# One program for two stages: feed turns inside the last attention half, score pieces from slot 15, other slots for weight units

## What was changed

- Both stages are in one block. `attend` and `feed` return one function for each engine; `feed`'s give a `turn(n)`, which `turns` calls among the slots of the last half: turn -5 at slot 14, -4 at slot 28, -3 at slot 40. Turn -2 comes before the last half's final denominators, and the rest after them.
- In place of the end of a block stand waits (`ready`) for what each first use in `feed` needs.
- In the last half all pieces take PSUM bank 0 of the three; the two others, and the memory of the even halves, are `feed`'s. The four transposes of the output projection's weight go from slots 4 to 7 to slots 1 to 4, and the load of the first hidden rows from slot 12 to 6.
- Score pieces begin at slot 15 instead of 19.
- The units' maxima and scaled rows come at slots 30 to 44 of a half, before at 15 to 34. The third unit of a half is rounded at slot 12, before at 16.

```diff
-    FIRST_SCORES = 19
+    FIRST_SCORES = 15
-    FIRST_AT = [{"load": 9, "max": 15, "bar": 24}, {"load": 10, "max": 16, "bar": 29},
-                {"load": 15, "max": 23, "bar": 34}]
+    FIRST_AT = [{"load": 9, "max": 30, "bar": 36}, {"load": 10, "max": 34, "bar": 40},
+                {"load": 15, "max": 38, "bar": 44}]
     SECOND_AT = [{"grid": 1, "round": 2, "turn": 10}, {"grid": 7, "round": 8, "turn": 16},
-                 {"grid": 15, "round": 16, "turn": 28}]
+                 {"grid": 11, "round": 12, "turn": 28}]
+    FEED_AT = {-5: 14, -4: 28, -3: 40}
...
             for r in range(KC):
-                half[4 + r].append((None, "o", r))
-            half[12].append((None, "hid", 0))
+                half[1 + r].append((None, "o", r))
+            half[6].append((None, "hid", 0))
+            for n, slot in FEED_AT.items():
+                half[slot].append((None, "f", n))
...
+    def count(key, bank=None):
         NUMBER[key] = len(NUMBER)
+        BANK.append(NUMBER[key] % NB if bank is None else bank)
+        ROUND.append(BANK[:-1].count(BANK[-1]))
     for i in range(-1, TURNS):
         for slot in range(-1, NS * SLOTS):
+            bank = 0 if i == TURNS - 1 and slot >= 0 else None
...
                 for piece in ORDER[i + 1][slot]:
-                    prepare(*piece, NUMBER.get(piece))
+                    if piece[1] == "f":
+                        feed_turn(piece[2])
+                    else:
+                        prepare(*piece, NUMBER.get(piece))
             if i >= 0:
                 attend_slot(i, NS, 0)
+        feed_turn(-2)
         finish(TURNS - 1)
+        for n in range(-1, NT):
+            feed_turn(n)
...
+    def ready(eng, what):
+        if what == "buffers":
+            for k in range(3):
+                eng.wait_ge(stack_in[1][k], stacked(TURNS - 1, k))
+            eng.wait_ge(work_made, NUMBER[TURNS - 1, "vt", NC - 1] + 1)
+            eng.wait_ge(values_made, (TURNS - 1) * NS)
+        elif what == "hidden":
+            eng.wait_ge(first_h_in, 16)
+        elif what == "proj":
+            for b in range(NB):
+                eng.wait_ge(work_free[b], 1 + max(ROUND[n] for key, n in NUMBER.items()
+                                                  if BANK[n] == b and key[:2] != (TURNS - 1, "d")))
+            eng.wait_ge(first_attn_in, 16 * LOADS)
+        elif what == "gate and up":
+            eng.wait_ge(wguT_in, 16)
+            eng.wait_ge(probs_made, TURNS * 2 * NS)
+        elif what == "scales":
+            eng.wait_ge(srow_in, 16 * 5)
+        elif what == "attention":
+            eng.wait_ge(out_copied, TURNS * NC)
+            eng.wait_ge(work_free[0], 1 + ROUND[NUMBER[TURNS - 1, "d", NC - 1]])
+        else:
+            chunk, batch = what
+            eng.wait_ge(attn_stored[chunk], 16 * G * (batch + 1))
```

More of the change, by code:

```diff
@@ L95, in build @@
         with ExitStack() as ctx:
-            attend(nc, ctx, identf, identb, xT, late, w_rows, woT, attn_in, (wguT, wdT, srow),
-                   x, tok_w, lora_a, lora_b, w_qkv.rearrange("(y g p) n -> y g p n", y=3, p=P), w_out,
-                   w_gate, w_up, w_down, down_idx, h_dram, attnT_dram, w_dram, wguT_dram, wscale_dram)
+            attention = attend(nc, top, ctx, identf, identb, xT, late, w_rows, woT, attn_in, (wguT, wdT, srow),
+                               x, tok_w, lora_a, lora_b, w_qkv.rearrange("(y g p) n -> y g p n", y=3, p=P), w_out,
+                               w_gate, w_up, w_down, down_idx, h_dram, attnT_dram, w_dram, wguT_dram, wscale_dram)
@@ L99, in build, with _ @@
+            ready = attention[-1]
         with ExitStack() as ctx:
-            feed(nc, ctx, identb, (wguT, wdT, srow), woT, attn_in, w_rows, h_dram, attnT_dram, out)
-def allocators(nc, ctx, block):
+            feeding = feed(nc, top, ctx, identb, (wguT, wdT, srow), woT, attn_in, w_rows, h_dram, attnT_dram, out,
+                           ready)
+            block = ctx.enter_context(nc.Block())
+            @block.sync
+            def _(sp):
+                attention[0](sp, feeding[0](sp))
@@ L105, in sb, with _, allocators @@
+            @block.gpsimd
+            def _(pool):
+                attention[1](pool, feeding[1](pool))
+            @block.tensor
+            def _(pe):
+                attention[2](pe, feeding[2](pe))
+            @block.scalar
+            def _(act):
+                attention[3](act, feeding[3](act))
+            @block.vector
+            def _(dve):
+                attention[4](dve, feeding[4](dve))
+def allocators(nc, top, ctx, stage):
     def sb(name, shape, dt=F32):
-        return ctx.enter_context(nc.sbuf_tensor(f"{block}_{name}", shape, dt))
+        return ctx.enter_context(nc.sbuf_tensor(f"{stage}_{name}", shape, dt))
@@ L108, in ps, with attend @@
     def ps(name, shape, dt=F32):
-        return ctx.enter_context(nc.psum_tensor(f"{block}_{name}", shape, dt))
+        return ctx.enter_context(nc.psum_tensor(f"{stage}_{name}", shape, dt))
     def sem(name):
-        return ctx.enter_context(nc.semaphore(f"{block}_{name}"))
+        return top.enter_context(nc.semaphore(f"{stage}_{name}"))
     return sb, ps, sem
-def attend(nc, ctx, identf, identb, xT, late, w_rows, woT, attn_in, feed_weights, x, tok_w, lora_a, lora_b,
+def attend(nc, top, ctx, identf, identb, xT, late, w_rows, woT, attn_in, feed_weights, x, tok_w, lora_a, lora_b,
@@ L118, in attend @@
            w_qkv, w_out, w_gate, w_up, w_down, down_idx, h_dram, attnT_dram, w_dram, wguT_dram, wscale_dram):
-    sb, ps, sem = allocators(nc, ctx, "attn")
+    sb, ps, sem = allocators(nc, top, ctx, "attn")
     ROWS = 3
-    onesf = sb("onesf", [P, HD])
     w = sb("w", [P, 3, 2, KC, P], F32R)
@@ L126, in attend @@
     vT = qk[:, 1, 0, :].bitcast(F32)
-    q_stack = [sb(f"q_stack{u}", [P, GH, S], F32R) for u in range(2)]
-    k_stack = [sb(f"k_stack{u}", [P, GH, S], F32R) for u in range(2)]
-    v = [sb(f"v{u}", [P, QT, P]) for u in range(2)]
+    q_stack, k_stack, v = zip(*[(sb(f"q_stack{u}", [P, GH, S], F32R), sb(f"k_stack{u}", [P, GH, S], F32R),
+                                 sb(f"v{u}", [P, QT, P])) for u in range(2)])
     probs = sb("probs", [P, 3, GH, C])
+    onesf = sb("onesf", [P, HD])
     part_max = sb("part_max", [P, 2, GH, QT])
@@ L228, in attend @@
     attn_made = sem("attn_made")
-    feed_in = sem("feed_in")
+    wguT_in = sem("wguT_in")
+    first_attn_in = sem("first_attn_in")
+    srow_in = sem("srow_in")
+    first_h_in = sem("first_h_in")
     attn_stored = [sem(f"attn_stored{u}") for u in range(2)]
@@ L431, in attend, with turns @@
     BANKED = ("w", "k", "q", "v", "vt", "s", "m", "uturn", "z", "o")
-    NUMBER = {}
-    def count(key):
+    NUMBER, BANK, ROUND = {}, [], []
+    def count(key, bank=None):
         NUMBER[key] = len(NUMBER)
+        BANK.append(NUMBER[key] % NB if bank is None else bank)
+        ROUND.append(BANK[:-1].count(BANK[-1]))
     for i in range(-1, TURNS):
         for slot in range(-1, NS * SLOTS):
+            bank = 0 if i == TURNS - 1 and slot >= 0 else None
             if slot == 0 and i >= 1:
-                count((i - 1, "d", NC - 1))
+                count((i - 1, "d", NC - 1), bank)
             if i >= 0 and slot >= 0 and (slot // SLOTS, slot % SLOTS) == ONES_AT:
-                count((i, "d", 0))
+                count((i, "d", 0), bank)
             for piece in ORDER[i + 1][slot]:
                 if piece[1] in BANKED:
-                    count(piece)
-    count((TURNS - 1, "d", NC - 1))
+                    count(piece, bank)
+    count((TURNS - 1, "d", NC - 1), 0)
     def freed(eng, *numbers):
         for n in numbers:
-            eng.wait_ge(work_free[n % NB], n // NB + 1)
-    def turns(prepare, attend_slot, finish, finish_slot):
+            eng.wait_ge(work_free[BANK[n]], ROUND[n] + 1)
+    def turns(prepare, attend_slot, finish, finish_slot, feed_turn):
         for i in range(-1, TURNS):
@@ L488, in x_cols, with sync @@
         return x[:, :, m % QT * P:(m % QT + 1) * P]
-    @block.sync
-    def _(sp):
+    def sync(sp, feed_turn):
         def load_w(i):
@@ L499, in load_hidden @@
             sp.wait_ge(work_made, NUMBER[None, "o", KC - 1] + 1)
-            sp.dma_start(w_rows[:, :, :], h_dram[0:LOADS, :, :].rearrange("u p n -> p u n")).then_inc(feed_in, 16)
+            sp.dma_start(w_rows[:, :, :], h_dram[0:LOADS, :, :].rearrange("u p n -> p u n")).then_inc(first_h_in, 16)
         def save_w(g):
@@ L563, in _, with gpsimd @@
                      ).then_inc(didx_in, 16)
[L564 to L570, removed]
+        turns(prepare, attend_slot, finish, 13, feed_turn)
+    def gpsimd(pool, feed_turn):
         def gather_token(m):
@@ L662, in _, with tensor @@
         pool.wait_ge(half_made, 2)
-        turns(prepare, attend_slot, finish, 11)
-    @block.tensor
-    def _(pe):
+        turns(prepare, attend_slot, finish, 11, feed_turn)
+    def tensor(pe, feed_turn):
         def token(kind, m):
@@ L694, in prepare @@
```

(97 more changed lines are left out.)

11 lines of the change are left out of this document (removed).

## The computation

```python
h = weight[x] + 2.0 * (lora_A[x] @ lora_B)                  # 2 x 1024 x 512, rank 16
q, k, v = split(layernorm(h) @ W_qkv.T)                     # 16 heads of 32
att = softmax(causal(q @ k.T / sqrt(32)))
h = h + (att @ v) @ W_out.T
def quantized(x, idx):          # rows scaled to a maximum of 448, rounded to float8_e4m3
def qlinear(x, W, idx):         # the same for the rows of W, then the product
g, u = qlinear(layernorm(h), w_gate), qlinear(layernorm(h), w_up)    # 1408 columns each
h = h + qlinear(silu(g) * u, w_down)
```

## Baseline

| what | before |
|---|---|
| median of 3 runs | 924.34 us (919.25 to 930.35) |
| profiled execution, its own time | 924.66 us |
| its span in the profile | 922.9 us |
| PE busy | 772.9 us (84%) |
| DVE busy | 640.2 us (69%) |
| ACT busy | 434.1 us (47%) |
| POOL busy | 472.9 us (51%) |
| mean granted TensorE clock | 0.91 of full |

### Its profile

How to read it: one execution, slowest core, us unless ns; L and a number is a source line. 1 busy time by engine, 2 the same in 40 slices (tenths; PEclk the granted TensorE clock), 3 DMA queues, 4 the chain that set the end, 5 groups by cost and what they waited for, 6 DMA issues and landing times. The chain is left out here.

```text
span 922.9 us, 11715 instructions
## 1 busy us (share of the span) xinstructions
PE 772.9 (84%) x4182; PEld 446.1 (48%) x4197; DVE 640.2 (69%) x971; ACT 434.1 (47%) x607; POOL 472.9 (51%) x356
## 2 busy tenths in 40 slices
PE   4899898997998799799799899989557998889754
PEld 1465565464465356356356446544224554445431
DVE  5737847848747873774574584684727999999992
ACT  1212136435535534444543543626325767676752
POOL 6742227834754575574583493680112365555532
PEclk9997589998998799789889899997878999999996
DMA  7463348036127106205403514541011111210000
GB/s 224 147 148 115 121 131 240 12 93 190 40 54 219 39 20 171 101 23 123 150 23 88 163 50 113 168 148 58 24 45 46 58 41 63 69 47 23 12 33 24
DMA packets 51503, 84.44 MB, mean 91 GB/s; under 512 B 20813, under 2 KB 29799, under 8 KB 50295
## 3 DMA queue, kind: packets, MB, share of 16 engines
q1 hardware_dynamic: 28727, 52.77, 19.0%
q0 software_dynamic: 6624, 18.49, 7.7%
q10 hardware_dynamic: 16096, 12.45, 4.6%
HBM read 36.48 MB, written 21.77 MB: 63 GB/s over the span
## 5 line engine op out<-in xcount | busy, mean ns | idle before, releaser
L416 POOL TENSOR_TENSOR attn_probs<-attn_probs 128x2048 f32<-128x2048 f32 (+3 forms) x70 | 233.4, 3335 | 119.6 <-PE attn_outT L779 72.3
L1115 DVE TENSOR_REDUCE attn_part_max<-attn_work 128x1 f32<-128x512 f32 (+3 forms) x384 | 192.2, 546 | 60.6 <-PE attn_work L741 35.0
L986 ACT ACTIVATE attn_probs<-attn_scoresT 128x1024 f32<-128x1024 f32 (+1 forms) x192 | 151.7, 811 | 137.8 <-PE attn_scoresT L825 82.5
L741 PE MATMUL attn_work<-attn_k_stack,attn_q_stack 96*128 96x512 f32 (+3 forms) x384 | 153.5, 457 | 42.2 <-DVE attn_part_max L1115 35.0
L716 PE MATMUL attn_work<-xT,attn_w 128*128 128x512 f32 x576 | 151.3, 414 | 8.4 <-DVE attn_qk L1085 8.4
L822 PE MATMUL attn_scoresT<-attn_q_stack,attn_k_stack 98*128 98x512 f32 (+3 forms) x384 | 131.9, 418 | 9.7 <-ACT attn_probs L986 6.7
L741 PEld LDWEIGHTS attn_work<-attn_k_stack,attn_q_stack 96*128 96x128 f32 x384 | 79.7, 220 | 110.1 <-DVE attn_part_max L1115 54.8
L716 PEld LDWEIGHTS attn_work<-xT,attn_w 128*128 128x128 f32 x576 | 109.2, 196 | 41.8 <-DVE attn_qk L1085 10.3
L1485 PE MATMUL feed_gu<-xT,feed_xT 128*128 128x352 bf16 x512 | 84.1, 319 | 24.9 <-DVE feed_gu_sb L1387 24.9
L1085 DVE TENSOR_TENSOR attn_qk<-attn_work,attn_qk 128x512 fp32r<-128x512 f32 x32 | 22.1, 691 | 98.4 <-ACT attn_qk L888 98.4
L779 PE MATMUL attn_outT<-attn_probs,attn_v 128*32 128x512 f32 (+3 forms) x768 | 87.3, 535 | 1.9 <-ACT attn_probs L986 1.1
(11 more groups left out here) (121 smaller groups left out, 1138.2 us busy)
## 6 DMA issues: line engine op xcount, KB each, us to landing
attn_q_stack<-attn_qk SPq DMA_DIRECT2D x96, 128.0 KB
attn_k_stack<-attn_qk POOLq DMA_DIRECT2D x64, 128.0 KB, 4.7
w_scratch<-attn_w SPq DMA_DIRECT2D x4, 1536.0 KB, 7.4
attn_w<-w_scratch SPq DMA_DIRECT2D x4, 1536.0 KB, 8.7
h_scratch<-attn_probs SPq DMA_DIRECT2D x16, 256.0 KB, 2.3
attn_k_stack<-attn_qk SPq DMA_DIRECT2D x32, 128.0 KB, 4.1
attnT_scratch<-attn_out_copy SPq DMA_DIRECT2D x16, 256.0 KB, 2.4
out_dram<-feed_y SPq DMA_DIRECT2D x16, 256.0 KB, 2.0
```

What stands on the lines that cost most here:

```text
L416: eng.tensor_tensor(sums_at(s), sums_at(s), probs[:, PROBS_SLOT[s], :, 0:nq], ALU.add).then_inc(probs_added, 1)
L741: mm = pe.matmul(bank[:, 0:nk], q_stack[u][0:3 * HD, h, t * P:(t + 1) * P], k_stack[u][0:3 * HD, h, k0:k0 + nk], start=True, stop=not diag ...
L986: act.activation(probs[:, PROBS_SLOT[s], hp * 2:hp * 2 + 2, 0:nq], scoresT[hp][:, :, 0:nq], ACT.Exp, scale=SM_SCALE).then_inc(probs_made, 1)
L1115: dve.tensor_reduce(part_max[:, k0 // C, h, t:t + 1], work[u][:, 0:nk], AX_X, ALU.max, negate=True).then_inc(work_free[u], 1)
```

## A guess before measuring

The prediction took the chain of latencies at the join, where no engine is full, as the bound; 924.3 us less 21 for the join and 6 for the score pieces gave 897 us, range 882 to 911.

## Measured

Slower: a run takes 3.8% more time than it did.

The changed kernel took 958.41 us (median of 4 runs, 957.45 to 962.72) beside 922.49 us for the kernel before on the same chips: a ratio of 1.038, interval 1.032 to 1.045, so 36 us slower. The profiled execution took 962.72 us, with a span of 960.8 us.

What follows compares the result with a forecast made beforehand.

Steps and rivals of the forecast that it cites:

- 21 us from joining the two stages: At the join of the stages: 34 us off the path, less 10 and 3.4 given back, about 21 us gained.
- 6 us from starting the score pieces four slots earlier and moving the unit maxima: In the seven halves with score pieces: four more slots and maxima elsewhere take 6 us of PE's 35.0 us wait.
- VectorE was busy only 54.4 of 82 us: In a half with score pieces: VectorE's load, given beside PE's waits for row maxima as grounds for the 6 us.
- to which the forecast gave all 35: In the seven halves with score pieces: PE waited 35.0 us in all for the row maxima.
- The strongest way to the other side: Feed turns' waits lengthen the last half by 30 us, operand stops cost 2 us per half: about 935 us; slower chance 0.03.
- 34 us off the path: At the join: from the last exponential at 658.4 to the first gate and up product at 692.7, up to 34 us.
- 10 for a longer last half: In the last half: three projections, VectorE's in-order work and transposes through one bank make it 10 us longer.
- 3.4 for the moved reciprocals: In the feed stage: the last four reciprocals, 3.4 us, move behind turn -2, where VectorE sets the pace.
- PE's 11 us for three projections: In the last half: 3 x 3.7 = 11 us more on PE, already busy 34.4 us out of about 40.
- The idle time at the join: At the join of the stages: PE stands idle for 15.4 us, within the 34 us to leave the path.
- the first product would wait only for the last exponential: At the join: with three ramp turns inside the last half, the first gate and up product waits only for that.

## Afterwards

### Why the prediction was wrong

It forecast 897 us, 27 us faster: 21 us from joining the two stages, and 6 us from starting the score pieces four slots earlier and moving the unit maxima. The kernel became 36 us slower, 958.4 beside 922.5 us.

**The main cause is the place of the unit maxima.** These are the row maxima of the feed-forward weights, with small instructions behind them that turn them into scales; the change moved them from slots 15 to 23 of a half to slots 30 to 38. The forecast counted this as part of a gain of 6 us, since VectorE was busy only 54.4 of 82 us in such a half, and put no cost on it. That step failed. Its 82 us were a window that took in all of half 6, which has no unit maxima, and some 20 us of half 5; in the six halves with unit maxima VectorE was busy 61 to 71% of the time, so the share itself was about right. A share of busy time says nothing of what else runs at the slot. At slots 30 to 38 the maxima fall into the densest score pieces, and into GpSimd's additions of 4.6 us each, one behind the other. The small instructions behind a maximum then wait until GpSimd has ended: the maximum of two columns took 2.9 us instead of 0.16, each time up to 0.02 us after an addition's end. In the first two halves the scaling behind it waited 2.35 and 2.97 us in the same way. PE stood 2.7 to 3.9 us behind these six waits, and at each of the six stops its granted clock fell to the 1.2 GHz level, for 88.7 us in all. In the seven halves that level held for about 151 us, before for 70, and the same matmuls kept PE busy 477 instead of 441 us. The loss is nearly all in the clock, 36 of the 40 us by which these halves grew: PE's idle time for the row maxima of the attention scores was 35.2 us in the whole kernel, before 35.0 (32 of them in the seven halves, to which the forecast gave all 35).

With only the maxima put back, the kernel took 928.0 us (ten executions, 915.9 to 935.9), a ratio to the kernel before of 1.000 (0.995 to 1.005). With only the score pieces put back to slot 19 it stayed at 957.6 us, a ratio of 1.038. With all slots as changed, but the small instructions behind the maxima replaced by a row reduction, a ScalarE scaling and a later reciprocal, it took 921.2 us, a ratio of 0.997 (0.993 to 1.002): these small instructions are the whole loss. Its trace has none of the six falls of the clock, and 66 us at the lower level.

**What is a wait and what is place.** With the score pieces at slot 19, the small instructions waited little (the maximum 0.68 us in place of 2.9, some 5 us in all), and yet cost some 26 us: a ratio of 1.038 with them, 1.009 without. There three falls of the clock stand at stops of PE of 1.06 us, or up to 1.8 us behind them, with no wait for GpSimd in them; the matmul right behind one of these stops took 0.79 us in place of 0.50. So in the changed kernel the trace ties 88.7 us at the lower clock level to the six waits, but a wait is not the only way in which a few small instructions between score maxima cost much. How much of the 37 us is the wait itself no run separates: the one that freed the small instructions from it also took two of the three from the slot. This step stays open.

**The strongest way to the other side that the forecast named**, a last half 30 us longer and score pieces that stop for their operands, did not come: the last half grew by 20.7 us, and PE's waits for stacked operands were 1.9 us in the whole kernel, before 2.9. The 935 us were priced for another mechanism; that they lie nearer to the measured 958 is luck.

**The join gained nothing in the time.** Forecast were 34 us off the path, less 10 for a longer last half and 3.4 for the moved reciprocals. With the join alone, all other slots as before, the kernel took 921.2 us, a ratio of 0.998 (0.994 to 1.002). Two terms of the sum failed:

- The longer last half was sized 10 us and measured 20.7 (22.1 with the join alone). The forecast counted PE's 11 us for three projections as if most would fit in idle time; they took 14.0 us, two of them partly at the lower clock level, and PE stood 8.5 us more for VectorE, which does the feed turn's work in order behind its additions.
- The idle time at the join held a drain of GpSimd of 11.0 us, and the forecast counted it as removed. Removing the end of the first block did not remove the drain, which moved to the end of the program, where the time from the last store's issue to the end grew from 2.5 to 9.9 us: 7.4 us given back. With the join alone and one drain instruction more in the last half, where GpSimd is idle for 28 us, the kernel took 913.2 us, ratio 0.989 (0.986 to 0.992): 8 us gained.

The sum as measured with the join alone: of the 34.3 us from the last exponential to the first gate and up product 0.4 were left, and the last half was 22.1 us longer, so that product came 11.8 us earlier (61.0 instead of 72.8 us after the last row maxima of the attention scores). 3.8 us of that were gone by the last store (8.0 us left), where 3.4 were forecast for the reciprocals, and 7.4 us went to the drain. That leaves 0.6 us in the traces. That the first product would wait only for the last exponential was right: it began 0.4 us after it, in the changed kernel and with the join alone.

**The 6 us for earlier score pieces** did not show. With the score pieces at 15 and the rounding at 12 beside early maxima, the ratio was 1.000 (0.995 to 1.005), beside 0.998 (0.994 to 1.002) without them: the intervals overlap. The wait that it was to shorten did get shorter: PE's idle time behind the row maxima was 22.0 us in place of 34.9, and the seven halves took 495 us in place of 500, each from one profiled execution. The run times do not show these 5 us. Slot 15 did help where the maxima were late and their small instructions out of the way: a ratio of 0.997 with the pieces at 15, 1.009 at 19.

### What to carry to other kernels

Before a VectorE instruction is moved, look at what GpSimd does at the new place, and at whether a producer on PE fills its banks meanwhile; the smallest two-input or scaling instruction can be the longest there, and a row reduction can pass. To read one tensor only is not enough: the scaling reads one, too. Where PE is near full, price a stop by the clock that follows it, not by its length alone. And when a block's end is removed, ask where its drains go: a long one can be put where its engine is idle, as here GpSimd's.

### What the runs showed of the hardware

- A two-input instruction and a scaling instruction of VectorE on one or two elements per partition waited for the end of GpSimd's two-input addition (2,918 to 2,942 ns in place of 158; up to 2.97 us for the scaling), while a row reduction at the same place took 155 to 156 ns all four times. The Trainium skill states the rule on its page "SBUF — State Buffer", section "Who interferes with whom": a VectorE instruction with two SBUF inputs contends with a GpSimd instruction that reads SBUF, `tensor_scalar` can contend as well, and `tensor_reduce` on trn2 never does. The traces agree in all three. A cast of 128x32 elements waited, too: 2.2 us in the changed kernel, to the end of an addition, where others took 0.18.
- TensorE's granted clock fell to the 1.2 GHz level at six stops of PE of 2.7 to 3.9 us, and in the kernel with the score pieces back at slot 19 at, or up to 1.8 us behind, three of 1.06 us; a matmul of 0.50 us took 0.79 then.
- The first drain of GpSimd after its indirect gathers took 11.03 to 11.04 us wherever it stood: between two blocks, at the end of the program, or in the middle of the last half. A second one took 1.37 us. The last gather had been issued over 100 us earlier. Each of these records begins with an addition of 1.26 us that still ran, so 9.7 us of the long one and 0.1 us of the short one come behind it. In the same way TensorE's drain of 4.0 us at the end lies over its last matmuls and is no cost of its own. That the gathers are the reason for the long one is an inference; no kernel without them was run.
